# Global attention: one ring of three PSUM banks for scores and side jobs, and the next batch's preparation placed among the current batch's steps

### What does this kernel compute?

```python
h = layernorm(x) * (1 + ca) + sa                      # per batch, ca, sa, ga from a small modulation
inner, outer = split_heads(h @ Wi), split_heads(h @ Wo)
attn = softmax(inner @ outer.T / sqrt(16), axis=-1)   # 1024 x 1024 per head
attn = attn * aperture[:, None] * expression[None, :]
attn = attn / (attn.sum(-1) + 1e-08)
x = x + ga * (rotate(attn @ split_heads(h @ Wv)) @ Wout)
```

### What does the change do?

Banks 0 to 3 stay with S^T and bank 4 holds every unit's sum (`ACC`). Banks 5 to 7 form a **ring** of three that all other jobs of TensorE take in turn, in an order fixed by a table: scores, turned maxima, turned results (`heads`), transposes of the input and of the result, projections, values, output tiles. Job n of the table uses bank 5 + n mod 3 and waits until job n - 3 has been taken.

All 256 scores of a batch now run 48 ahead (`AHEAD = MU + 16`), four in every one of the 64 steps, so that the last twelve steps do the first scores of the next batch. The side jobs, one at most per step, stand in given steps: results in step 8u + 2, maxima in 8u + 4, the result's transposes of the batch before in 5 to 8, its output tiles (two to a bank) in 9, 11, 13, 15, the next batch's input transposes in 23 to 27, its eight projections in 29 to 43, its eight value tiles between 38 and 51. A side job takes its place in the ring between the step's first and second score; a projection's second half, an output's second tile and the turning of the maxima are issued after the third score.

ScalarE now takes `hT` and all of `cvT`; VectorE keeps two of the four operations of `split_block`, and GpSimd does the other two (`low_parts`). The loop over batches is now written out for the first and the last batch, with six turns of the hardware loop between them. SyncE's order follows: inputs and parts are loaded and stored during the steps, and the stacks of a group are waited for before the parts of the next batch overwrite them.

```diff
-AHEAD = MU + 12
-NEXT = -(-(NU * MU - AHEAD) // 4)
-CV_BANKS = (4, 5, 0, 1)
+AHEAD = MU + 16
+NE = NU * NT
+ACC, RING = 4, 5
...
+        between = {}
+        for u in range(NU):
+            between[NT * u + 2] = ("heads", u - 1)
+            between[NT * u + 4] = ("maxima", u + 1)
+        for kind, places in (("cvT", (5, 6, 7, 8)), ("out", (9, 11, 13, 15)), ("hT", (23, 24, 25, 27)),
+                             ("proj", (29, 31, 33, 35, 37, 39, 41, 43)), ("v", (38, 40, 45, 46, 47, 48, 49, 51))):
+            for n, e in enumerate(places):
+                between[e] = (kind, n)
+        ring = []
+        for e in range(NE):
+            ring += [("score", AHEAD + 4 * e), *([between[e]] if e in between else []),
+                     *(("score", AHEAD + 4 * e + j) for j in range(1, 4))]
...
+        def bank(at):
+            return RING + at % 3
...
+        def periods(eng, batch):
+            batch(0, True, False)
+            with eng.Fori(1, B - 1) as b:
+                batch(b, False, False)
+            batch(B - 1, False, True)
```

On SyncE, one batch:

```diff
+            def batch(b, first, last):
+                gate(b, not first)
+                if not last:
+                    next_x(b + 1)
+                maxima_in(b, 1)
+                maxima_in(b, 2)
+                stacks(b, 2)
+                if not first:
+                    x1_out(b - 1)
+                    x_in(b)
+                maxima_in(b, 3)
+                maxima_in(b, 4)
+                stacks(b, 3)
+                if not last:
+                    stacks_landed(b)
+                    split_out(b + 1, range(0, 4))
+                maxima_in(b, 5)
+                if not last:
+                    split_out(b + 1, range(4, BLOCKS))
+                maxima_in(b, 6)
+                if not last:
+                    split_landed(b + 1)
+                    stacks(b + 1, 0)
+                maxima_in(b, 7)
+                if not last:
+                    maxima_in(b + 1, 0)
+                    stacks(b + 1, 1)
```

On TensorE (`early` issues heads, transposes, the first half of a projection, values and the first output tile; `late` the maxima, the second half and the second tile):

```diff
+            def bank_free(b, at, first, last):
+                at -= 3
+                while at >= 0 and absent(*ring[at], first, last):
+                    at -= 3
+                taken(b, *(ring[at] if at >= 0 else ("score", AHEAD + at)))
...
+                for e in range(NE):
+                    q0, job = AHEAD + 4 * e, between.get(e)
+                    if job and absent(*job, first, last):
+                        job = None
+                    more = e + 1 < NE or not last
+                    if more:
+                        st(b, e + 1, 0)
+                    next_score(q0)
+                    if job:
+                        bank_free(b, place[job], first, last)
+                        early(b, *job, bank(place[job]))
+                    if more:
+                        st(b, e + 1, 1)
+                    next_score(q0 + 1)
+                    next_score(q0 + 2)
+                    if job:
+                        late(b, *job, bank(place[job]))
+                    pv(b, e, first)
+                    next_score(q0 + 3)
```

On VectorE, one step, and on GpSimd the new `low_parts`:

```diff
+                    next_maximum(q0)
+                    if kind == "heads":
+                        normalise(b, n, src)
+                    next_maximum(q0 + 1)
+                    next_maximum(q0 + 2)
+                    if kind == "maxima":
+                        rows(b, n, src)
+                    elif kind == "proj":
+                        split_block(b + 1, n, src, True)
+                    elif kind == "out":
+                        residual(b, n, src)
+                    elif kind == "v":
+                        logits(b + 1, n, src)
+                    next_maximum(q0 + 3)
+                    if (q0 + 3) % MU == MU - 1 and not absent("score", q0 + 3, first, last):
+                        split(b, (q0 + 3) // MU)
...
+            def low_parts(b, n):
+                gp.wait_ge(s_rest, b * (2 * BLOCKS) + (2 * n + 2))
+                gp.nop(nofuse=True)
+                gp.tensor_copy(parts[:, n % 4, 1], rest[:, n % 2]).then_inc(s_part, 1)
+                gp.wait_ge(s_part, b * (2 * BLOCKS) + (2 * n + 1))
+                gp.nop(nofuse=True)
+                gp.tensor_tensor(parts[:, n % 4, 2], rest[:, n % 2], parts[:, n % 4, 1], ALU.subtract).then_inc(s_part, 1)
```

More of the change, by code:

```diff
@@ L230, in build @@
         s_cvT_ps = sem("s_cvT_ps")
[L231 removed]
+        s_cvT = sem("s_cvT")
         s_att_ps = sem("s_att_ps")
@@ new lines, in late, with batch, next_score @@
+            def late(b, kind, n, to):
+                if kind == "maxima":
+                    maxima(b, n, to)
+                elif kind == "out":
+                    out_tile(b, 2 * n + 1, to)
+                elif kind == "proj":
+                    project(b + 1, n, 1, to)
+            def batch(b, first, last):
+                def next_score(q):
+                    if not absent("score", q, first, last):
+                        at = place["score", q]
+                        bank_free(b, at, first, last)
+                        score(b, q, bank(at))
+                for e in range(NE):
[17 more added lines that the diff above has]
+                    next_score(q0 + 3)
@@ new lines, in _ @@
+            for at, (kind, n) in enumerate(first_ring):
+                b = 0 if kind in ("score", "maxima") else -1
+                if at >= 3:
+                    was, wn = first_ring[at - 3]
+                    taken(0 if was in ("score", "maxima") else -1, was, wn)
+                if kind == "score":
+                    score(0, n, bank(at))
+                else:
+                    early(b, kind, n, bank(at))
+                    late(b, kind, n, bank(at))
+            st(0, 0, 0)
@@ L703, in _ @@
             for t in range(NT):
[L704 to L709 removed]
+                if t % 2 == 0 and t >= 4:
+                    pe.wait_ge(s_x1, FREE + (B - 1) * 4 + t // 2 - 1)
+                out_tile(B, t, bank(1 + t // 2 % 2))
             def w2_block(w, l, n):
@@ new lines, in batch @@
+            def batch(b, first, last):
+                for e in range(NE):
+                    kind, n = between.get(e, (None, 0))
+                    if absent(kind, n, first, last):
+                        kind = None
+                    more = e + 1 < NE or not last
+                    if more:
+                        exp(b, e + 1, 0, first)
+                    if kind == "hT":
+                        take_hT(b + 1, n, bank(place[kind, n]))
+                    elif kind == "v":
+                        take_v(b + 1, n, bank(place[kind, n]), True)
+                    elif kind == "cvT":
+                        take_cvT(b, n, bank(place[kind, n]))
+                    if more:
+                        exp(b, e + 1, 1, first)
+                    if e % NT == NT - 1:
+                        take_result(b, e // NT)
+                    if e == 53 and not last:
+                        gates(b + 1)
@@ L884, in blk @@
+            for c in range(4):
+                take_hT(0, c, bank(place0["hT", c]))
+            for t in range(NT):
+                take_v(0, t, bank(place0["v", t]), False)
+            gates(0)
+            exp(0, 0, 0, True)
+            exp(0, 0, 1, True)
+            periods(act, batch)
+            for c in range(4):
+                take_cvT(B, c, bank(1 + c % 2))
             def blk(name, w, l, it):
@@ L1110, in normalise @@
                     .then_inc(s_conv, 1)
-            def residual(b, t):
-                if t == 0:
-                    dve.wait_ge(s_xr_in, b * 16 + 16)
-                dve.wait_ge(s_att_ps, b * NT + t + 1)
-                dve.tensor_tensor(xr[:, t, :], psum[:, 2 + t % 2, 0:D], xr[:, t, :], ALU.add).then_inc(s_x1, 1)
-            def start(b, last=None):
-                def take(q):
-                    maximum(b, q)
-                    if q == MU - 1:
-                        split(b, 0)
-                interleave(take, lambda t, steps: last is not None and "add" in steps and residual(last, t),
-                           lambda: rows(b, 0))
@@ L1150, in batch @@
-                normalise(b, NU - 1)
-                if more:
-                    logits(b + 1, True)
-                for c in (1, 3):
-                    dve.wait_ge(s_cvT_ps, b * 4 + c + 1)
-                    dve.tensor_copy(cvT[:, c % 2, (c // 2) * HALF:(c // 2 + 1) * HALF], psum[:, CV_BANKS[c], :]) \
-                        .then_inc(s_cvT[1], 1)
-                if more:
-                    gates(b + 1)
-                    start(b + 1, last=b)
-                else:
-                    for t in range(NT):
-                        residual(b, t)
+                        if e == 54:
+                            gates(b + 1)
```

471 lines of the change are left out of this document (215 added, 256 removed).

### What did one profiled run look like?

One profiled execution on the slowest core, in us unless ns is written; L12 is line 12 of the kernel. 1 busy time (PEld: TensorE's weight loads), 2 busy tenths in 40 slices (PEclk: granted clock), 3 DMA queues, 4 the chain that ended last, 5 costly groups with the idle time before them and its releaser, 6 DMA issues.

```text
span 5743.6 us, 93748 instructions
## 1 busy us (share of the span) xinstructions
PE 5265.5 (92%) x29772; PEld 3081.9 (54%) x29772; DVE 4255.0 (74%) x11183; ACT 2725.2 (47%) x5409; POOL 1022.7 (18%) x1341
## 2 busy tenths in 40 slices
PE   4989898989898988899999999999999999999998
PEld 1232323232323232577777777776777776777776
DVE  5878686878687876677777777777777777777776
ACT  0535353535353545444444444454454454444544
POOL 1010100101010100222222222222222222222221
PEclk7989898999898999999999999999999999999999
DMA  4332322232323130000000000000000000000000
GB/s 106 94 60 34 60 34 60 33 60 33 60 34 67 35 62 16 33 7 9 8 7 26 13 7 9 8 7 26 12 7 10 6 7 27 11 6 10 6 8 6
DMA packets 163936, 161.02 MB, mean 28 GB/s; under 512 B 26100, under 2 KB 155976, under 8 KB 163408
## 3 DMA queue, kind: packets, MB, share of 16 engines
q1 hardware_dynamic: 163536, 156.42, 13.1%
HBM read 111.48 MB, written 44.09 MB: 27 GB/s over the span
## 4 chain that ended last, share of the span: by engine, by line
PE 68%; DVE 19%; issue 6%; DMA 2%; SPq 2%; POOL 1%; ACT 1%; DVEq 0%; POOLq 0%; ACTq 0%
PE psum L811 13%; PE psum L743 9%; PE psum L613 8%; DVE mx L1071 8%; PE psum L583 7%; PE psum L718 6%; PE psum L782 4%; PE psum L791 4%; PE psum L603 4%; PE psum L774 3%; PE psum L766 3%; PE psum L755 2%; DVE big_s L1267 2%; PE psum L552 2%; DMA stack<-parts_d 1%
## 5 line engine op out<-in xcount | busy, mean ns | idle before, releaser
L1071 DVE TENSOR_REDUCE mx<-psum 128x1 f32<-128x512 f32 x2048 | 1323.2, 686 | 338.9 <-PE psum L583 334.6
L865 ACT ACTIVATE pr<-psum 128x1024 f32<-128x1024 f32 x1024 | 1000.2, 1021 | 1061.3 <-PE psum L603 1061.2
L583 PE MATMUL psum<-stack 96*128 96x512 bf16 x2048 | 833.7, 413 | 187.4 <-DVE mx L1071 89.7
L906 ACT ACTIVATE big_s<-big_s,mxl_s 128x256 f32<-128x256 f32 x1024 | 507.5, 496 | 656.1 <-DVE mxl_s L1275 656.1
L811 PE MATMUL psum<-hlT_s,w_sb 128*128 128x128 f32 (+1 forms) x6144 | 786.9, 281 | 24.3 <-DVE hlT_s L1312 21.9
L811 PEld LDWEIGHTS psum<-hlT_s,w_sb 128*128 128x128 f32 (+1 forms) x6144 | 693.0, 180 | 158.2 <-ACT hlT_s L921 55.3
L743 PE MATMUL psum<-wqkv_sb,uT_s 128*128 128x512 f32 x1536 | 748.7, 610 | 1.0 <-DVE uT_s L1228 1.0
L583 PEld LDWEIGHTS psum<-stack 96*128 96x128 bf16 x2048 | 198.8, 97 | 979.4 <-DVE mx L1071 866.4
L603 PE MATMUL psum<-stack 99*128 99x512 bf16 x2048 | 628.3, 390 | 19.8 <-issue 18.3
L613 PE MATMUL psum<-pr,vg 128*32 128x512 f32 x4096 | 549.4, 610 | 0.4 <-ACT pr L865 0.4
L766 PE MATMUL psum<-kT_s,qz_s 128*128 128x256 f32 x2048 | 517.9, 391 | 0.0
(11 more groups left out here) (166 smaller groups left out, 6534.4 us busy)
## 6 DMA issues: line engine op xcount, KB each, us to landing
stack<-parts_d SPq DMA_DIRECT2D x384, 128.0 KB, 6.4
parts_d<-parts SPq DMA_DIRECT2D x64, 384.0 KB, 2.5
hn<-in_x SPq DMA_DIRECT2D x8, 1024.0 KB, 9.2
xr<-in_x SPq DMA_DIRECT2D x8, 1024.0 KB, 5.7
x_d<-xr SPq DMA_DIRECT2D x8, 1024.0 KB, 4.4
tab<-tab_d SPq DMA_DIRECT2D x32, 256.0 KB, 2.6
mask_s<-in_mask SPq DMA_DIRECT2D x64, 128.0 KB, 2.3
out_x<-o_s SPq DMA_DIRECT2D x64, 128.0 KB, 1.7
```

The source lines that it names most:

```text
L583: pe.matmul(psum[:, 6 + kh, :], stack[0:KS, g % 2, 0, u % 2, h, a * P:(a + 1) * P], stack[0:KS, g % 2, 1, kh, h, :], start=True, stop=True ...
L865: act.activation(pr[:, e % 2, 2 * pair:2 * pair + 2, :], psum[:, 2 * pair:2 * pair + 2, :], ACT.Exp, scale=DH ** -0.5).then_inc(s_exp, 1)
L906: ins = act.activation(w["big"][:, h, :], w["big"][:, h, :], ACT.Exp, bias=w["mx"][:, h:h + 1], accum_out=w["z"][:, h:h + 1])
L1071: dve.tensor_reduce(mx[:, u % 2, m, kh:kh + 1], psum[:, 6 + kh, :], AX.X, ALU.max).then_inc(s_max, 1)
```

### How fast was the old version?

| | |
|---|---|
| median of 3 runs | 5743.0 us (5729.33 to 5743.41) |
| the profiled execution | 5745.48 us; from its first to its last instruction 5743.6 us |
| busy: TensorE, VectorE, ScalarE, GpSimd | 92%, 74%, 47%, 18% of the span |
| mean granted TensorE clock | 0.967 |
| the last batch of the first part is stored | from 2295.05 us on |

### Did it help?

New time over old: 0.9727, so faster.

The changed kernel takes **5583.1 us** (5576.0 to 5589.1 over four runs) where the kernel before takes 5741.9 in the same comparison: a ratio of 0.9727, interval 0.9711 to 0.9743. The forecast was 5563, its range 5470 to 5655. The profiled execution took 5589.1 us, 0.1% above the median.

The account below looks back on a forecast made before the run. TensorE and VectorE wait for each other once per step over two banks; batch ends add waits and slow clock. Terms sum to 252.2 us a middle batch, 24.6 less; batches together save 182: 5563 us, range 5470 to 5655.

Parts of the forecast that it names:

- work at full clock: TensorE's steps, projections, values, output tiles and transposes in one middle batch, without waits: 219.4 us.
- splits, with the port: After each of eight units per batch, the third score waits 1.41 us: 11.3; VectorE slowed by GpSimd at three: 1.9.
- projections: A projection step's last score waits 0.7 us for VectorE to release the projection's bank; eight per batch: 5.6 us.
- values, statistics, gates: Values (0.4 us each, logits after the third reduction), statistics and gates on VectorE: 6 us a batch together.
- branch: Wait at the batch loop's branch, 3.08 us as before, and about 1 us of slow clock behind it: 4 together.
- slow clock: Granted clock falls behind some split waits: three a batch at about 1.3 us each, 4 us; bounds none and eight.
- The third bank lets the step be 2.83: In a plain step, now 3.13 us, the third bank frees each bank before its turn, so TensorE never waits: 2.83.
- The transpose's place makes the third score wait for the split: After a split, the third score needs the first's bank, whose reduction queues behind the split: 2.93 against 1.52 us, loss 1.41.
- The port: GpSimd work lengthens VectorE's splits at unit 1, steps 35 and 43: 1.9 us a batch; the skill's rule: 9 more.
- falls at every split: Rival: the clock falls at every split, 5 more falls a batch, 6.5 us: 5615 us; chance 0.17.
- Stacks in time: Stack loads arrive before a group's first score, 4.6 us of cover at the tightest; rival, late stacks: 5800 us, chance 0.04.
- Rows of maxima in time: Waits for rows of maxima at a step's first S^T were listed as a sign of being wrong.

Follow-up runs that it names:

- The last run: Changed kernel with maxima transpose at its step's end, batches written out, 62 extra VectorE instructions between the parts, projection and value jobs moved: 5456.0 us, 0.9510.

### Why was the prediction right?

The mechanism, the sign and the size held; the gain was 86% of the one forecast (156.3 of 182). The sum came nearer than its terms, which is luck in part: work, branch and slow clock took some 8 us a batch more than forecast, splits, projections and values some 4.5 less. One middle batch (1166.81 to 1422.73) against the sum of 252.2:

| term, us | forecast | measured | from |
|---|---|---|---|
| work at full clock | 219.4 | 222.1 | 255.9 less the rest |
| splits, with the port | 11.3 + 1.9 | 11.4 | 1.36, 1.49, 1.14, 1.14, 1.83, 1.83, 1.49, 1.14 |
| projections | 5.6 | 5.2 | eight of 0.63 to 0.70 |
| values, statistics, gates | 6 | 3.7 | 2.2 logits, the rest of 12.9 |
| branch | 3.1 | 4.8 | 4.8 to 5.4, mean 5.1 |
| slow clock | 4 + 1 behind the branch | 8.7 | sum over 1 us, mean of six batches 9.0 |

The work is what is left over here. The last run has neither branch nor slow clock in its middle batches; busy time of one of them, columns as in the earlier trace rows:

```profile
1082.98:1317.68 234.70, 223.18 (x1194) 80.36 (x1193) 195.98 (x384) 139.29 (x155) 40.88 (x37) 1.00 0.32 57
```

TensorE is busy for 223.2 us of it, so the forecast's 219.4 missed some 3 to 4 us of work.

- *The third bank lets the step be 2.83.* Shown, by the plain step and by the run with two scores on their way. The rest of the change needs it: without the third score on its way the time is 0.3% under that of before.
- *The transpose's place makes the third score wait for the split.* Shown by moving it: 0.9727 became 0.9603. An ordinary wait is 1.14 rather than 1.41.
- *The port.* 0.7 at each of steps 35 and 43 and 0.35 at step 11, some 1.7 against 1.9. (The 1.49 at step 51 is not the port: no operation of that split is longer than 0.18.) At steps 35 and 43 GpSimd's subtraction was under way when the split began, and the split's first operation ended 0.04 behind it. At step 11 the whole split lies under GpSimd's normalisation (unit 2's split, where the forecast had unit 1's). The timelines of VectorE and GpSimd there:

```profile
1212.06 0.17 DVE L1165 TENSOR_TENSOR mr<-m 128x16 f32<-128x16 f32 x1
...
1212.52 0.49 DVE L1169 TENSOR_TENSOR m<-mr,m 128x16 bf16<-128x16 f32 x1
```

```profile
1210.03 7.23 POOL L1524 TENSOR_SCALAR hn<-hn,mv,rs 128x256 f32<-128x256 f32 x6 [0.18 <-POOL rs L1520]
```

  Both operations of VectorE read two inputs from SBUF, and only the second grew. The rule of the Trainium skill (SBUF — State Buffer, Who interferes with whom), that such an instruction contends with a GpSimd one that reads SBUF, for a port pair that is an exclusive lock, fits steps 35 and 43; at step 11 it would have held up the 0.17 too, as far as the profile's spans on GpSimd, which are rough, can tell. The sum by that rule, 9 us a batch, did not come.
- *The clock* is the term that was mis-sized most, and by the price of a fall. A fall was put at 1.3 us, three a batch, and 1 us more behind the branch. The six middle batches have three to five falls each, four in the mean with those behind the branch, of some 2.3 us; the dearer of them, some 3 us, keep the clock at 0.5 for some 6.8 us. The forecast assumed 2 to 3, from one row. The next row of that trace:

```profile
586.00:588.00 2.00, 2.00 (x9) 0.56 (x11) 1.17 (x2) 1.82 (x2) 1.85 (x2) 0.64 0.01 2
```

  So the fall of before lasted until about 587.4 and cost 1.7 us, not 1.3. The rival "falls at every split" is out: the waits of 1.14 made none. The Trainium skill (TensorE: Matmul & The Clock Gate, A second HAM failure mode), which the forecast named with that rival, tells of cycling through PSUM banks that swings the clock; the runs agree so far as waits at banks made these falls, and went with them.
- *The branch* was carried over from the kernel before at 3.08. There the DMA share was 0.35 over the wait (700.06 to 703.14); the new order puts the load of a stack over it, and the price became 5.1. That a load could be late was weighed as a rival; that it lengthens the wait at a branch was not.
- *Stacks in time*: no wait in the middle batches. In the run that holds the load back they come 1.7 to 3.4 us late there.
- *Rows of maxima in time*: held in the middle batches, not in the first, whose unit 1 waits 5.07 us for them, with a fall of some 3 us behind it. A wait of this kind was among the forecast's own signs of being wrong. Why the rows come late there is not shown.
- *By batches* (forecast in brackets). First: 32.4 (34), in part by luck, as the 5.07 and its fall were not in the sum and no fall came at steps 36 and 44. Middle: 116.5 (148); of the 31 that are missing 23 are the terms above, and some 8 are that six batches of before took 1653.1 and not 6 x 276.8, the last having no branch. Last: -0.9 (0). The set-up (3.8) and the second part (4.4) gained what was not forecast, but neither can be put down to the change: in the runs above whose set-up is untouched the first product comes at 138.4 to 149.0, and in nine of the thirteen kernels with the new order the second part takes 3442 to 3450 us, 3448.6 before.

### What carries over to other kernels?

A third bank pays where two engines pass banks to and fro and each waits for the other once in every step; but every rare job with a place in the ring passes its wait on to the job three places later, so put it where most other work lies under that wait. When work is moved away from a loop's end, look at what now lies over the branch: a large load there made the wait at the branch about twice as long. And when an edit gains in its own part and the total does not move, compare the unchanged part of the program before judging the edit: here it hid 68 us in one run and some 10 in another.

### Hardware behaviour that was not expected

- The wait at a loop's branch is not one number. For TensorE it was 2.2 to 2.8 us with the DMA engines almost idle, 2.9 to 3.2 in the kernel before at a share of 0.31 to 0.40, and in all runs with a load at 1.15 over it 4.5 to 5.9 (once 3.8); for VectorE 3.0 or 5.3 with the same loop at two places in its program. The Trainium skill (Runtime: NRT & Kernel Launch, Instruction fetch mechanics) says that a taken branch out of the window held on chip forces a fetch by DMA; TensorE's waits, longer with more traffic on the DMA engines, agree with it. No run here shows what it is about the place.
- Slow clock cost 1.6 to 1.7 or some 3 us (2.5 to 3.3) a fall in the changed kernel, nothing between, and a wait of 1.5 us made one in some batches and not in others.
- VectorE's short operations under GpSimd's work were lengthened now and then and not each time: 0.87 in place of 0.17 at steps 35 and 43, and at step 11 one of 0.49 right behind one of 0.17.
